# A graph attention kernel on eight cores: where the softmax mask is added

## The edit

The mask matmul goes from both softmaxes, and with it the wait of TensorE for the mask. The mask stays in float32 in SBUF. VectorE's one maximum over all heads becomes one instruction for each head (for each graph in the second softmax): it adds the mask to the leaky scores, multiplies by -1, writes the result back in place, and takes the minimum into the bias of the exponential. The exponentials read the negated scores with a scale of -1.

```diff
--- before.py
+++ after.py
@@ -139,7 +139,7 @@
         sel = sb("sel", [P, COLS])
         adj_i = sb("adj_i", [P, 2, P], I32)
         adj_f = sb("adj_f", [P, P])
-        mask_bf = sb("mask_bf", [P, P], BF16)
+        mask = sb("mask", [P, P], BF16)
         deg = sb("deg", [P, 1])
 
         adj_t = sb("adj_t", [P, P], F32R)
@@ -548,7 +548,7 @@
             def mask_cast():
 
                 dve.wait_ge(adj_ready, 1)
-                dve.tensor_scalar(mask_bf[:, :], adj_f[:, :], 0.0, NEG, ALU.is_le, ALU.mult).then_inc(mask_ready, 1)
+                dve.tensor_scalar(mask[:, :], adj_f[:, :], 0.0, NEG, ALU.is_le, ALU.mult).then_inc(mask_ready, 1)
 
             def a_rows_split():
 
@@ -695,8 +695,12 @@
 
             def soft_max(p, b):
 
+                if p.is_first() and b == 0:
+                    dve.wait_ge(mask_ready, 1)
                 wait(dve, "scores_leaky", p, b + 1)
-                dve.tensor_reduce(zm[p.k][:, b, :], zt[:, b, :, :], X, ALU.max, negate=True).then_inc(S["scores_max"], 1)
+                for hd in range(H):
+                    last = dve.tensor_tensor_reduce(zt[:, b, hd, :], zt[:, b, hd, :], mask[:, :], -1.0, 3.0e38, ALU.add, ALU.min, zm[p.k][:, b, hd:hd + 1])
+                last.then_inc(S["scores_max"], 1)
 
             def soft_sum(p, b):
 
@@ -706,7 +710,9 @@
             def soft_max2(p, s=None):
 
                 wait_part(dve, "scores2_leaky", p, s)
-                dve.tensor_reduce(ym[p.k][:, part(s)], yt[p.e][:, part(s), :], X, ALU.max, negate=True).then_inc(part_done("scores2_max", s), 1)
+                for b in range(2) if s is None else (s,):
+                    last = dve.tensor_tensor_reduce(yt[p.e][:, b, :], yt[p.e][:, b, :], mask[:, :], -1.0, 3.0e38, ALU.add, ALU.min, ym[p.k][:, b:b + 1])
+                last.then_inc(part_done("scores2_max", s), 1)
 
             def soft_sum2(p, s=None):
 
@@ -962,7 +968,7 @@
                 wait(act, "scores_max", p, b + 1)
                 wait(act, "probs_ready", p, b + 1, lag=1)
                 for hd in range(H):
-                    act.activation(zp[:, b, hd, :], zt[:, b, hd, :], ACT.Exp, bias=zm[p.k][:, b, hd:hd + 1],
+                    act.activation(zp[:, b, hd, :], zt[:, b, hd, :], ACT.Exp, bias=zm[p.k][:, b, hd:hd + 1], scale=-1.0,
                                    accum_out=zs[p.k][:, b, hd:hd + 1]).then_inc(S["exps_done"], 1)
 
             def wh2_copy(p, b):
@@ -1011,7 +1017,7 @@
                 wait_part(act, "scores2_max", p, s)
                 wait(act, "probs2_ready", p, lag=1)
                 for b in range(2) if s is None else (s,):
-                    act.activation(yp[p.e][:, b, :], yt[p.e][:, b, :], ACT.Exp, bias=ym[p.k][:, b:b + 1],
+                    act.activation(yp[p.e][:, b, :], yt[p.e][:, b, :], ACT.Exp, bias=ym[p.k][:, b:b + 1], scale=-1.0,
                                    accum_out=ys[p.k][:, b:b + 1]).then_inc(S["exps2_done"], 1)
 
             def a2_copy(p, s=None):
@@ -1257,12 +1263,9 @@
                 if p.is_first() and b == 0:
                     pe.wait_ge(rowsel_ready, 1)
                 wait(pe, "rows_third", p)
-                if p.is_first() and b == 0:
-                    pe.wait_ge(mask_ready, 1)
                 bank = ps[:, SCORES_BANK[p.k][b], :]
                 parts = f_parts[p.e][:, b * P:(b + 1) * P]
-                mm(bank.rearrange("p (h m) -> p h m", h=H), ident_bf[:, :], mask_bf[:, :].unsqueeze(1).broadcast_to([P, H, P]), True, False)
-                mm(bank.rearrange("p (h m) -> p h m", h=H), parts, rowsel[:, 0:H, :], False, False)
+                mm(bank.rearrange("p (h m) -> p h m", h=H), parts, rowsel[:, 0:H, :], True, False)
                 for hd in range(H):
                     last = mm(bank[:, hd * P:(hd + 1) * P], rowsel[:, H + hd, :], parts, False, hd == H - 1)
                 last.then_inc(S["scores_done"], 1)
@@ -1293,8 +1296,7 @@
                 wait(pe, "rows2_copied", p)
                 graphs = range(2) if s is None else (s,)
                 both = ps[:, bank(SCORES2_BANK, p, s), 0:2 * P].rearrange("p (b m) -> p b m", b=2)
-                mm(both[:, part(s), :], ident_bf[:, :], mask_bf[:, :].unsqueeze(1).broadcast_to([P, len(graphs), P]), True, False)
-                mm(both[:, part(s), :], g_parts[p.e][:, :], rowsel[:, 2 * graphs[0]:2 * graphs[-1] + 1:2, :], False, False)
+                mm(both[:, part(s), :], g_parts[p.e][:, :], rowsel[:, 2 * graphs[0]:2 * graphs[-1] + 1:2, :], True, False)
                 for b in graphs:
                     last = mm(both[:, b, :], rowsel[:, b * 2 + 1, :], g_parts[p.e][:, :], False, b == graphs[-1])
                 last.then_inc(part_done("scores2_done", s), 1)
```

## What the kernel has to compute

```python
def _gat_heads(x, adj, W, a):
    Wh = jnp.einsum('bnf,hfo->bhno', x, W)
    f1 = jnp.einsum('bhno,ho->bhn', Wh, a[:, :O])
    f2 = jnp.einsum('bhno,ho->bhn', Wh, a[:, O:])
    e = f1[:, :, :, None] + f2[:, :, None, :]
    e = jnp.where(e > 0, e, LEAKY_ALPHA * e)
    e = jnp.where(adj[None, None] > 0, e, NEG_INF)
    attn = jax.nn.softmax(e, axis=-1)
    return jnp.einsum('bhnm,bhmo->bhno', attn, Wh)

h = relu(layernorm(x))
h = elu(_gat_heads(h, adj, W_heads, a_heads))              # 4 heads, concatenated
out = elu(_gat_heads(h, adj, W_out[None], a_out[None]))    # 1 head
x = x + layernorm(relu(out @ w1 + b1) @ w2 + b2 + out) * gamma + beta
h = relu(layernorm(x))
x = x + deg * (h @ Wi.T + b) + adj @ (h @ Wj.T)
```

## Where the time went without the edit

| | |
|---|---|
| median of 3 runs | 133.97 us (133.54 to 134.44) |
| the profiled execution's own time | 133.58 us |
| its span, first to last instruction | 131.8 us |
| TensorE (PE) busy | 124.4 us, 94% |
| TensorE weight loads (PEld), overlapping PE | 100.7 us, 76% |
| VectorE (DVE) busy | 92.1 us, 70% |
| ScalarE (ACT) busy | 85.6 us, 65% |
| GpSimd (POOL) busy | 85.6 us, 65% |
| PE by fortieths of the span | 4999989999999999999999999999999899999980 |
| granted TensorE clock by fortieths | 9999999999999999999999999999999999999997 |

### Its profile

How to read it: one execution, slowest core, us unless ns; L and a number is a source line. 1 busy time by engine, 2 the same in 40 slices (tenths; PEclk the granted TensorE clock), 3 DMA queues, 4 the chain that set the end, 5 groups by cost and what they waited for, 6 DMA issues and landing times. The chain is left out here.

```text
span 131.8 us, 2612 instructions; the slowest of 8 cores (129.6 to 131.8 us)
## 1 busy us (share of the span) xinstructions
PE 124.4 (94%) x816; PEld 100.7 (76%) x816; DVE 92.1 (70%) x279; ACT 85.6 (65%) x218; POOL 85.6 (65%) x118
## 2 busy tenths in 40 slices
PE   4999989999999999999999999999999899999980
PEld 1374437687898999889999899999988677865840
DVE  2657949899829653872473953977889985789790
ACT  7244669999999998688378747559435665241510
POOL 3300720309589989886999879999997895352520
PEclk9999999999999999999999999999999999999997
DMA  3799894000000000000000000000000020000222
GB/s 82 164 295 322 205 325 164 0 5 0 2 0 5 0 0 2 0 5 0 0 0 7 2 0 0 0 5 0 0 0 0 5 80 2 0 0 0 80 79 85
DMA packets 2749, 6.33 MB, mean 48 GB/s; under 512 B 416, under 2 KB 816, under 8 KB 2608
## 3 DMA queue, kind: packets, MB, share of 16 engines
q1 hardware_dynamic: 2736, 6.17, 15.7%
HBM read 5.12 MB, written 1.05 MB: 47 GB/s over the span
## 5 line engine op out<-in xcount | busy, mean ns | idle before, releaser
L448 POOL TENSOR_TENSOR h_lo<-lend,h_hi 128x512 fp32r<-128x512 f32 x16 | 20.5, 1284 | 1.9 <-ACT h_hi L994 1.9
L1155 PE MATMUL ps<-wo_hi,h_hi 128*128 128x256 f32 x64 | 19.5, 304 | 0.0
L1155 PE MATMUL ps<-wo_hi,h_lo 128*128 128x256 f32 x64 | 18.1, 282 | 0.0
L1155 PE MATMUL ps<-wo_lo,h_hi 128*128 128x256 f32 x64 | 18.0, 282 | 0.0
L693 DVE SCALAR_TENSOR_TENSOR lend<-lend,ps 128x512 f32<-128x512 f32 x16 | 10.8, 683 | 9.8 <-POOL lend L455 7.3
L1155 PE MATMUL ps<-at,wv 128*128 128x128 f32 x128 | 17.2, 276 | 0.0
L1155 PEld LDWEIGHTS ps<-at,wv 128*128 128x128 f32 x128 | 15.8, 191 | 0.3 <-issue 0.2
L1138 PE MATMUL ps<-ident_bf 128*128 128x512 bf16 x30 | 11.6, 484 | 1.9 <-POOL ident_bf L402 1.9
L965 ACT ACTIVATE lend<-lend,zm 128x128 f32<-128x128 f32 x32 | 12.4, 397 | 0.1
L1155 PEld LDWEIGHTS ps<-wo_lo,h_hi 128*128 128x128 f32 x64 | 12.2, 191 | 0.0
L1155 PEld LDWEIGHTS ps<-wo_hi,h_hi 128*128 128x128 f32 x64 | 12.2, 190 | 0.0
(11 more groups left out here) (194 smaller groups left out, 355.1 us busy)
## 6 DMA issues: line engine op xcount, KB each, us to landing
xa<-in_all SPq DMA_DIRECT2D x4, 256.0 KB, 8.0
lend<-in_all SPq DMA_DIRECT2D x2, 512.0 KB, 6.9
wo<-in_all SPq DMA_DIRECT2D x1, 1024.0 KB, 12.3
rows_bc<-in_all SPq DMA_DIRECT2D x1, 768.0 KB, 13.0
out<-res SPq DMA_DIRECT2D x3, 256.0 KB, 2.1
l1w_sb<-in_all SPq DMA_DIRECT2D x1, 512.0 KB, 13.4
ffn_sb<-in_all SPq DMA_DIRECT2D x1, 512.0 KB, 14.0
out<-res SPq DMA_DIRECT2D x2, 128.0 KB, 2.5
```

Of the source, the lines that this page charges most:

```text
L448: pool.tensor_tensor(h2_lo[:, u, :, :].rearrange("p c n -> p (c n)"), h2v[u % 2][:, :], h2_hi[:, u, :, :].rearrange("p c n -> p (c n)").bi ...
L1155: return pe.matmul(out_, lhs, rhs, start=start, stop=stop)
```

## A guess before measuring

TensorE, busy in 94% of the span, was taken to bound the kernel; of 2.3 us of mask matmuls saved, about 0.8 was counted on after VectorE's added work and GpSimd's limit, giving 133.2 us, range 131.9 to 135.5.

## Measured

The kernel now needs 9.2% more time.

The kernel became slower: 146.31 us against 134.06 us before, a ratio of 1.0922 (95% interval 1.0855 to 1.099). The profiled execution took 146.27 us and its span is 144.5 us.

The account below looks back on a forecast made before the run.

Parts of the forecast that it names:

- TensorE bounds the kernel: Where the change acts, TensorE is busy in 94% of the span and nine tenths or more of nearly every slice, 6 to 125 us.
- the mask matmuls are 2.3 us of it: TensorE's mask matmuls that go: eight of 512 columns at 0.23 us, three of 256, two of 128; 2.3 us in all.
- A head steps at 0.22 us, four at 0.88: First softmax on VectorE: four 128-column head instructions replace one 0.59 us maximum, 0.29 us more for each graph.
- 2.6 were forecast: VectorE's added work: 2.3 us over eight graphs in the first softmax, and about 0.3 us in the second.
- On the chain from scores to probabilities: The matmul's saved 0.23 us and VectorE's added 0.29 us nearly cancel; gain only where TensorE has work to go on with.
- VectorE's full stretch from 20 to 36 us: Four of eight maxima stand here; four times 0.29 us of VectorE against four times 0.23 of TensorE, about even.
- GpSimd as a second limit: GpSimd, full from about 60 to 98 us, makes TensorE wait and takes back part of the other four graphs' 0.9 us.
- The strongest way to the slower side: Heads of about 0.42 us without read-out overlap delay four graphs' probabilities by 4.4 us: 136.1 us; slower by over 1%: 0.20.

## Afterwards

### Why the prediction was wrong

The forecast was 133.2 us, a gain of 0.8 us; the kernel took 146.31 us. The main cause: a VectorE instruction that reads two operands from SBUF, and comes up while one of GpSimd's instructions runs, stands until that one has ended. (All of GpSimd's long instructions here read SBUF; whether one that doesn't would hold it up too is not shown.) The old maximum had one input; each new instruction has the scores and the mask, both in SBUF. Undisturbed, the instruction of one head took 0.28 us; 17 of the 40 were held up, the longest took 1.41 us, and each of the 17 ended 0.13 to 0.15 us after a GpSimd instruction. With a one-input instruction in its place, which leaves out the mask and keeps the negation, write-back, accumulation and read-out, the kernel took 134.15 us: 12.2 of the 12.25 us lost hang on the second input. With the scores read from PSUM and the mask from SBUF all 40 instructions took 0.26 to 0.29 us, so it is two inputs in SBUF, not two inputs as such. And it is not this kind of instruction alone: a plain addition of the mask to all heads, both inputs in SBUF, took up to 1.82 us where an undisturbed one took 0.69.

The Trainium skill has the rule, in "SBUF — State Buffer", section "Who interferes with whom": a VectorE instruction with two SBUF inputs contends with a GpSimd instruction that reads SBUF; the contention is an exclusive lock on a shared pair of ports, and the order of issue decides which of the two is blocked. The traces agree: 1.34 us for a head that came 0.12 us after the start of a GpSimd instruction of 1.31 us, and in the kernel with one addition for all heads a GpSimd instruction of 1.07 us behind the addition, where the same operation takes 0.65. The section also says that a VectorE instruction with at most one SBUF input, outside the modes that use two ports, does not contend, and it leaves the form of tensor_scalar which writes out its accumulator out of those that can enter such a mode. That agrees with the 0.28 us of each of those instructions beside a busy GpSimd.

Step by step:

- TensorE bounds the kernel, and the mask matmuls are 2.3 us of it. This held in kind where nothing was held up: with the matmuls gone and one-input maxima TensorE's busy time fell from 124.4 to 122.6 us. In the changed kernel TensorE no longer set the time everywhere: it stood for 18.6 of 144.5 us, against 7.4 of 131.8 before.
- A head steps at 0.22 us, four at 0.88, "or 0.29 us more than the one maximum". This is the step that failed. The 0.22 us are right for an instruction that isn't held up (25.81 to 26.03 us: 0.22). But the price came from reductions whose first input lay in PSUM, and was carried over to instructions with both in SBUF, with no term for GpSimd. Eight heads of one pair took 5.78 us instead of about 1.7, and VectorE's busy time rose by 13.7 us where 2.6 were forecast; with the one-input instructions it rose by 1.7 (92.1 to 93.8).
- On the chain from scores to probabilities the saved matmul and the longer maxima were to nearly cancel, and 0.8 us of gain was to be left. Without held-up heads the change is worth nothing: the kernel with one-input instructions that write back and read out, which is the work that the forecast priced, took 134.15 us against 134.08 us for the kernel before timed beside it. A gain of 0.9 us came only when the write-backs and read-outs went too (133.02 against 133.88 us); that it lies near the forecast 0.8 us is chance.
- Where the loss would lie: the forecast looked at VectorE's full stretch from 20 to 36 us and at GpSimd as a second limit. The heads were held up where GpSimd works: only 2 of the 16 heads of the first two pairs, as GpSimd stood idle beside most of them, but 7 of the 8 instructions of the second softmax. The largest single loss was at 43 to 51 us: VectorE's fixed order put the split of the last pair's rows behind eight heads, five of them held up, and TensorE stood for 3.9 us. With the change in the first softmax alone the kernel took 142.19 us, so by subtraction the second softmax, with 8 of the 40 instructions, brought about 4 us.
- The strongest way to the slower side named a head of 0.42 us that doesn't overlap with its read-out, and 136.1 us. The side was right, its mechanism and its time were not: instruction and read-out overlapped (0.21 to 0.22 us from head to head).
- The warning stood in the profile of before: a product of 256 columns with both inputs in SBUF had a mean of 828 ns (one of them took 1.39 us, over a GpSimd instruction of 1.29), against 420 ns for a subtraction of as many columns with an input in PSUM. A mean of twice the usual for one shape was the row to open.

The profiled executions show roughly how the loss splits between waits of TensorE and the clock that fell to 1.2 GHz after the longest of them. Against the kernel with one-input instructions that write back and read out (span 131.6 us), the changed kernel's span is 12.9 us longer. TensorE stands 10.4 us more in it, and is busy 2.5 us more over the same 803 matmuls (125.9 against 123.4). By an estimate from the granted clock of 0.50 from 51 to 55 us, about 2 of these 2.5 us are the clock's.

### What to carry to other kernels

Price a VectorE instruction by a row with its operands in the same memories and with GpSimd as busy as it will be: with two inputs in SBUF it cost here what was left of GpSimd's instruction and its own columns on top, and several short ones in a row paid that again and again. When equal shapes have unequal lengths in a profile, lay the two engines' timelines side by side and compare the ends. Moving an operand to PSUM removes that wait, but if a bank is then held longer the order of TensorE can pay for it: here about 7 us.

### What the runs showed of the hardware that was not expected

- VectorE and GpSimd took turns, one for one: five heads in a row each waited for another GpSimd instruction (1.41, 0.68, 1.37, 1.34, 0.68 us against 1.28, 0.65, 1.32, 1.31, 0.65). GpSimd hardly paid (its largest group rose from 1284 to 1299 ns). That this is because it waits only for a short head is a reading, but the kernel with one addition of 512 columns fits it: there GpSimd was busy for 87.8 us, against 86.0 with the heads and 85.6 before.
- What a held-up instruction took after GpSimd's end went by its columns: 0.13 to 0.15 us for a head of 128, 0.27 to 0.28 us for an addition of 256, 0.55 us for one of 512.
- After TensorE had stood for 3.9 us its granted clock was 0.50 (1.2 GHz) from 51 to 55 us, and eight matmuls took 2.02 us instead of 1.05. In the kernel with one-input instructions that write back and read out it was 1.00 in the same stretch.
